# Moving the raw weight loads of the first batch from the GpSimd queue to the SyncE queue

### What does this kernel compute?

```python
def reference(x, ctx_1024, ...):                 # x 16x512x512, ctx 16x77x512, float32
    x = x + xattn(layernorm(x), ctx_1024, w_sim, b_sim, W_qv, b_qv)
    x = x + ffn(layernorm(x), W1, b1, theta, w_real, w_imag, W2, b2)

def xattn(hc, hq, ...):
    Sim = (hc @ w1)[:, :, None] + (hq @ w2)[:, None, :] + einsum('bid,bjd->bij', hc * w3, hq) + b_sim
    hq_hat = softmax(Sim, axis=2) @ hq
    hc_bar = einsum('bi,bid->bd', softmax(max(Sim, axis=2)), hc)[:, None, :]
    return concatenate([hc, hq_hat, hc * hq_hat, hc * hc_bar]) @ W_qv + b_qv     # W_qv 2048x512

def ffn(x, ...):                                  # W1 512x2048, W2 2048x512
    hidden = x @ W1 + b1
    imag = w_imag * sin(theta + hidden * 0.1)
    q = hidden + (cos(theta) * w_real + sin(theta) * w_imag) * imag * 0.1
    return relu(q) @ W2 + b2
```

### Which lines change?

The two functions that issue the raw loads, and their calls, go from the GpSimd program to the SyncE program, between the stores that are there. The first two W1 slices are now loaded after the whole opening of SyncE's program. In a step, the load of W1 slice `f + 2` stands ahead of the store of slice `f + 1`, and the load of tile `p + 1` ahead of the store of tile `p`. The separate semaphores of the GpSimd loads (`w_fetched`) go; the cast waits for a higher count on `w_raw_in`.

```diff
--- before.py
+++ after.py
@@ -182,7 +182,7 @@
         c_tr = sem("c_tr"); c_thi = sem("c_thi"); c_tlo = sem("c_tlo"); c_g = sem("c_g")
         c_mm = sem("c_mm"); c_copy = sem("c_copy"); c_out = sem("c_out")
         ag1 = sem("ag1"); ag2 = sem("ag2"); va1 = sem("va1"); va2 = sem("va2")
-        w_raw_in = [sem(f"w_raw_in{i}") for i in range(2)]; w_fetched = [sem(f"w_fetched{i}") for i in range(2)]; w1_raw_in = [sem(f"w1_raw_in{i}") for i in range(2)]
+        w_raw_in = [sem(f"w_raw_in{i}") for i in range(2)]; w1_raw_in = [sem(f"w1_raw_in{i}") for i in range(2)]
         w_in = [sem(f"w_in{i}") for i in range(NW2)]; w_st = [sem(f"w_st{i}") for i in range(NW2)]
         w1_in = [sem(f"w1_in{i}") for i in range(NW1)]; w1_st = [sem(f"w1_st{i}") for i in range(NW1)]
         w_hi = sem("w_hi"); w_lo = sem("w_lo")
@@ -407,6 +407,12 @@
                 stack_load(n, hq_raw, hq_tail, ctx_flat, ctx_in)
                 stack_load(n, hqw_raw, hqw_tail, hqw_dram, ctx_in)
 
+            def raw_tile_load(p):
+
+                need(sp, w_lo, count_of(0, p) - 1)
+                src = tile_source(p, False, w2_dram, [wqv_dram[2, :, c] for c in range(C)])
+                sp.dma_start(w_raw[:, p % 2], src).then_inc(w_raw_in[p % 2], 16)
+
             def tile_store(p):
                 sp.wait_ge(w_lo, count_of(0, p) + 1)
                 sp.dma_start(tile_source(p, False, w2x_dram, wqx_dram),
@@ -416,6 +422,10 @@
             def first_tile_load(c):
                 need(sp, w_lo, c - 1)
                 sp.dma_start(w_raw[:, c % 2], wqv_dram[2, :, c]).then_inc(w_raw_in[c % 2], 16)
+
+            def raw_w1_load(f):
+                need(sp, w1_lo, f - 1)
+                sp.dma_start(w1_raw[:, f % 2], w1_dram[:, :, f * P:(f + 1) * P]).then_inc(w1_raw_in[f % 2], 16)
 
             def w1_store(f):
                 sp.wait_ge(w1_lo, f + 1)
@@ -477,22 +487,29 @@
                              ).then_inc(out_stored, 16)
 
             def attention_first():
-                pass
+                raw_w1_load(0)
+                raw_w1_load(1)
 
             def body(b, par, first, last):
                 n, pn = b + 1, 1 - par
                 for f in range(FT):
                     if f == 0 and first:
                         w1_store(0)
-                    if f == 0 and not last:
-                        ctx_load(n)
+                        raw_tile_load(0)
                     if first and f in (1, 3):
                         for k in range(GAP + f - 1, GAP + f + 1):
                             product_out(k)
-                    if first and f < FT - 1:
+                    if f == 0 and not last:
+                        ctx_load(n)
+                    if first and f < FT - 2:
+                        raw_w1_load(f + 2)
+                        w1_store(f + 1)
+                    if first and f == FT - 2:
                         w1_store(f + 1)
                     if first:
                         for p in splits(f, last):
+                            if p + 1 < STREAM:
+                                raw_tile_load(p + 1)
                             tile_store(p)
                     if f == 4 and not first:
                         store(b - 1, pn)
@@ -856,7 +873,7 @@
 
             def tile_high(p):
                 s = slot_of(p)
-                sc.wait_ge(w_fetched[p % 2], 16 * (p // 2 + 1))
+                sc.wait_ge(w_raw_in[p % 2], 16 * (C // 2 + p // 2 + 1))
                 wait_left(sc, 0, p, False)
                 need(sc, w_st[s], 16 * (p // NW2))
                 nc.scalar.copy(ws[:, s, 0], w_raw[:, p % 2]).then_inc(w_hi, 1)
@@ -1539,19 +1556,7 @@
                 po.wait_ge(ready, count)
                 po.tensor_tensor(r[:, t0:t1], v[:, t0:t1], mhalf[:, t0:t1], ALU.pow).then_inc(done, 1)
 
-            def raw_tile_load(p):
-
-                need(po, w_lo, count_of(0, p) - 1)
-                src = tile_source(p, False, w2_dram, [wqv_dram[2, :, c] for c in range(C)])
-                po.dma_start(w_raw[:, p % 2], src).then_inc(w_fetched[p % 2], 16)
-
-            def raw_w1_load(f):
-                need(po, w1_lo, f - 1)
-                po.dma_start(w1_raw[:, f % 2], w1_dram[:, :, f * P:(f + 1) * P]).then_inc(w1_raw_in[f % 2], 16)
-
             def attention_first():
-                raw_w1_load(0)
-                raw_w1_load(1)
                 first_rstd(vareps_x, rstd_x, 0, RT, va1, 1, rs1)
                 deviation_first(1)
                 first_rstd(vareps, rstd, 0, 2, va2, 1, rs2)
@@ -1561,14 +1566,6 @@
                 n, pn = b + 1, 1 - par
                 for f in range(FT):
                     g = FT * b + f
-                    if first and f == 0:
-                        raw_tile_load(0)
-                    if first and f < FT - 2:
-                        raw_w1_load(f + 2)
-                    if first:
-                        for p in splits(f, last):
-                            if p + 1 < STREAM:
-                                raw_tile_load(p + 1)
                     weights(b, f, first, last)
                     if last:
                         continue
```

### What did one profiled run look like?

The page is one execution under the profiler, slowest core; times in us unless marked ns, Lnnn a source line. Parts: engine busy times, 40 slices in busy tenths (PEclk is TensorE's granted clock), DMA queues, the critical chain, the costliest instruction groups (busy, mean ns, idle before and its releaser), DMA issues.

```text
span 2045.6 us, 25249 instructions
## 1 busy us (share of the span) xinstructions
PE 1987.0 (97%) x9057; PEld 1629.4 (80%) x9057; DVE 1357.1 (66%) x2406; ACT 965.6 (47%) x1669; POOL 399.2 (20%) x826
## 2 busy tenths in 40 slices
PE   6888899999999999999999999999999999999999
PEld 4667688888888888888888888888888888888887
DVE  5667576776757667576676757677675766757554
ACT  6374363544536355453635536354453635445343
POOL 0121221212222121221211222121222212121110
PEclk9899999999999999999999999999999999999999
DMA  8256675747657475674747667574765747566473
GB/s 258 93 200 210 224 250 150 226 140 214 205 160 236 132 230 159 189 229 140 241 125 229 183 172 236 150 224 137 221 197 161 236 136 229 157 183 216 137 211 124
DMA packets 136275, 386.22 MB, mean 189 GB/s; under 512 B 24976, under 2 KB 26328, under 8 KB 136152
## 3 DMA queue, kind: packets, MB, share of 16 engines
q0 software_dynamic: 80064, 290.49, 47.5%
q1 hardware_dynamic: 56088, 94.13, 14.2%
HBM read 343.81 MB, written 40.76 MB: 188 GB/s over the span
## 4 chain that ended last, share of the span: by engine, by line
PE 69%; DVE 16%; ACT 7%; issue 5%; DMA 2%; POOL 1%; SPq 0%; DVEq 0%; ACTq 0%; POOLq 0%
PE acc L522 13%; PE acc L524 13%; PE acc L523 13%; PE hid L524 8%; PE hid L522 8%; PE hid L523 8%; DVE ph L1166 3%; DVE h L1156 3%; PE mis L624 3%; ACT act L886 2%; DVE st_x L1055 2%; DVE kk L1164 2%; DVE tmp_w L1218 1%; DMA w_raw<-in_L_ffn_W 1%; ACT ph L877 1%
## 5 line engine op out<-in xcount | busy, mean ns | idle before, releaser
L522 PE MATMUL hid<-T,w1s 128*128 128x512 f32 x1024 | 404.4, 395 | 5.8 <-DVE ws L1045 4.1
L522 PE MATMUL acc<-ws,act 128*128 128x512 f32 x1024 | 404.8, 395 | 2.7 <-DVE ws L1045 1.6
L524 PE MATMUL hid<-T,w1s 128*128 128x512 f32 x1024 | 400.5, 391 | 0.0
L523 PE MATMUL hid<-T,w1s 128*128 128x512 f32 x1024 | 400.1, 391 | 0.0
L524 PE MATMUL acc<-ws,act 128*128 128x512 f32 x1024 | 399.5, 390 | 0.0
L523 PE MATMUL acc<-ws,act 128*128 128x512 f32 x1024 | 399.4, 390 | 0.0
L877 ACT ACTIVATE ph<-hid,hbias 128x512 f32<-128x512 f32 x256 | 176.0, 687 | 399.8 <-PE hid L524 399.8
L886 ACT ACTIVATE act<-h 128x512 fp32r<-128x512 f32 x256 | 161.9, 632 | 390.1 <-DVE h L1156 368.9
L1170 DVE SCALAR_TENSOR_TENSOR act<-h,act 128x512 fp32r<-128x512 f32 x256 | 177.3, 693 | 198.3 <-ACT act L886 198.3
L1164 DVE TENSOR_SCALAR kk<-ph 128x512 f32<-128x512 f32 x256 | 108.8, 425 | 280.5 <-ACT ph L877 280.5
L1496 POOL DMA_DIRECT2D ws<-w2x_dram x240 | 127.7, 532 | 748.6 <-PE acc L524 732.9
(11 more groups left out here) (166 smaller groups left out, 2764.8 us busy)
## 6 DMA issues: line engine op xcount, KB each, us to landing
w1s<-w1x_dram POOLq DMA_DIRECT2D x240, 512.0 KB, 4.2
ws<-w2x_dram POOLq DMA_DIRECT2D x240, 512.0 KB, 3.9
ws<-wqx_dram POOLq DMA_DIRECT2D x56, 512.0 KB, 4.2
xin<-in_x SPq DMA_DIRECT2D x15, 1024.0 KB, 6.9
X<-in_x SPq DMA_DIRECT2D x15, 1024.0 KB, 8.3
out_x<-X SPq DMA_DIRECT2D x15, 1024.0 KB, 4.5
w_raw<-in_L_ffn_W POOLq DMA_DIRECT2D x32, 256.0 KB, 6.1
w1x_dram<-w1s SPq DMA_DIRECT2D x16, 512.0 KB, 5.8
```

The costliest lines, as they stand in the source:

```text
L522: pe.matmul(dst, w_hi, m_hi, start=start, stop=False)
L523: pe.matmul(dst, w_hi, m_lo, start=False, stop=False)
L524: mm = pe.matmul(dst, w_lo, m_hi, start=False, stop=stop)
```

### How fast was the old version?

| | before |
|---|---|
| median of 3 runs | 2048.38 us (2047.39 to 2050.02) |
| profiled execution | 2047.39 us, span 2045.6 us |
| TensorE (PE) busy | 97% |
| VectorE (DVE), ScalarE (ACT), GpSimd (POOL) busy | 66%, 47%, 20% |
| software queue (GpSimd's issues) | 290.49 MB |
| hardware queue (SyncE's issues) | 94.13 MB |
| PE busy in 100 to 200 us, in 200 to 260 us, in 260 to 380 us | 86.1, 49.9, 119.7 us |

### What did the forecast say?

TensorE, busy 97%, was taken to bound the kernel, except in batch 0, paced by ScalarE and VectorE. Late W1 loads +18 us and slice 14 -4 us gave +14 us: 2062 us, range 2045 to 2078.

### Faster or slower?

Slower: a run takes 0.73% more time than it did.

| | before | after |
|---|---|---|
| median | 2049.2 us (2047.39 to 2051.88, 4 runs) | 2064.56 us (2063.52 to 2064.68, 4 runs) |
| profiled execution, span | 2047.39 us, 2045.6 us | 2065.42 us, 2063.6 us |
| software queue, hardware queue | 290.49 MB, 94.13 MB | 281.05 MB, 103.57 MB |
| VectorE and ScalarE busy | 1357.1 us, 965.6 us | 1356.5 us, 966.6 us |

The ratio after to before is 1.0073, 95% interval 1.0055 to 1.0090: slower by 15.4 us. VectorE and ScalarE do the same work; 9.44 MB of loads went from one queue to the other. The two profiled spans are 18.0 us apart, more than the medians, as the execution traced before was the fastest of its four and the one traced after lies just above its four. What differs is mostly time in which engines wait, and it lies in batch 0.

What follows compares the result with a forecast made beforehand.

Steps and rivals of the forecast that it cites:

- TensorE bounds the kernel, but not batch 0: Whole span: TensorE is busy 97%; only in batch 0, where raw weights are loaded, do ScalarE and VectorE set the pace.
- The loop closes and costs 2.3 us a slice: Batch 0, W1 slices: cast, low part, store, next load, next cast; 9.8 us a slice estimated, against 7.5 before.
- The 5.8 us: Batch 0 on SyncE's queue: time that a W1 load behind a 512 KB store was taken to add.
- Eight slices for +18 us: Batch 0: 8 W1 slices at 2.3 us each, nearly all reaching the end as later batches have no TensorE slack.
- Giving back 4 us at slice 14: Batch 0: SyncE's load avoids GpSimd's variance steps and the 10.13 us cast wait; TensorE's queued work limits it to -4 us.
- The other side: Batch 0: loads land in 3 us, TensorE's lead hides lateness, slice 14's wait returns; about 2041 us, faster given 0.17.
- The 3 us: Slice 14 in batch 0, 215.98 to 219.13: the landing time the rival assumed for loads on SyncE's queue.

### Why was the prediction right, and where its terms were luck?

The forecast was 2062 us in a range of 2045 to 2078, most likely slower; the measured time is 2064.56 us against 2049.2 before, ratio 1.0073 (1.0055 to 1.0090). In what follows a slice is one of the 16 pieces of 128 columns of W1, loaded raw, cast by ScalarE (its high part) and completed by VectorE (its low part); a tile is such a piece of W2 or W_qv.

**The main cause.** On SyncE the raw load of a W1 slice comes after the store of a weight tile, and SyncE waits at that store until the tile's low part is ready. The load, whose own condition has long been met, leaves late; ScalarE, which works in order, waits for it at the cast, and behind the cast stand the relu and then the low parts that end in the next store. TensorE in the end waits for the late low parts: 12.0 us at W1 slices, where it had waited 1.7. With the W1 load issued one step earlier, ahead of that store, and everything else kept on SyncE, the kernel took 2040.86 us in place of 2064.56. With the W1 loads alone back on GpSimd it took 2045.87 us. With all loads on GpSimd's queue but held until the same tile was done, it took 2078.55 us: the late issue costs the time on either queue.

**TensorE bounds the kernel, but not batch 0.** Right. From TensorE's first product of slice 15 to the end of the span it is 2045.6 - 247.0 = 1798.6 us before and 2063.6 - 264.3 = 1799.3 us after. The 17.3 us that TensorE has lost by then are carried to the end.

**The loop closes and costs 2.3 us a slice.** The prediction had up to 12 us a slice, from 6.4 us between cast and store and 5.8 us for a load behind a 512 KB store, and took 9.8 us as an estimate between that and the 7.5 us of before. The trace shows 9.9 us from slice 5 to slice 12: on average 4.9 us from cast to store and 5.0 us from store to next cast. The loop is the mechanism as forecast; that 9.8 hits 9.9 is partly luck. One of the seven steps, that to slice 9, took 13.4 us, as its load left behind a 1024 KB load; the other six took 9.3 us on average. The 5.8 us were the median landing of GpSimd's loads before the change, not of loads behind a store, and nothing was given for how much less VectorE work the other slices have.

**Eight slices for +18 us.** Close, by terms that were not right one by one. From slice 5 to slice 12 there are seven steps, and they made the casts 16.6 us later. Another 6.1 us came earlier, at slice 4, which the prediction did not count: its cast comes at 124.89 us in place of 118.36, as its load leaves behind the first tile store and behind a 1024 KB load of the next input rows, and takes 7.4 us. So the cast of slice 12 is 23.3 us late. But what counts is TensorE, and there the delay stops growing at slice 10: its first product comes at 193.68 us in place of 174.24, which is 19.4 us, and at slice 12 it is 19.6 us. TensorE has queued work by then; before the change it reached slice 12 at 217.84 us, 37.9 us after the cast. The term of 18 us measured 19.4, or 20.3 from TensorE's start on slice 0, which came 0.9 us earlier than before.

**Giving back 4 us at slice 14.** The cast of slice 14 waited 10.13 us before, since GpSimd issued the load behind its variance steps. On SyncE it waits 3.70 us, and from slice 13 to slice 15 the casts take 23.99 us in place of 31.98: 8.0 us back. The argument that TensorE's queued work would swallow a good part of this holds. TensorE's delay falls only from 19.6 us at slice 12 to 17.3 us at slice 15, so about 2.3 us are given back where 4 were forecast. Two other kernels say the same. With the W1 loads alone on GpSimd the cast of slice 14 came at 215.91 us after a wait of 9.44 us; with all loads on SyncE and the W1 loads a step earlier it came at 206.97 us without a wait. That is 8.9 us earlier, but the times are only 5.0 us apart, and 1.0 us of that is there already at TensorE's slice 0.

**A part that the prediction left out.** TensorE did not only wait longer, it also ran slower. After the idle 6.73 us before slice 9 its products took 0.63 us each, where before and after that stretch most take 0.39; from 176 to 192 us the mean granted clock was 0.61, most of it at the lower level of 1.2 GHz. Over the span the same 9057 products kept it busy for 5.0 us more (1992.0 against 1987.0 us), and it was idle for 13.0 us more (71.6 against 58.6 us). Together these are the 18.0 us between the two profiled spans.

**The other side.** The prediction's strongest rival was about 2041 us, if the loads landed in 3 us and TensorE's lead hid the late issue. The 3 us were taken from a load on GpSimd's queue. Landing did become quicker on SyncE's (4.4 us against 6.1), which agrees with what the Trainium skill says under "DMA: Bandwidth & Descriptors", section "Issuing engine by pattern", that the hardware path of SyncE is generally the faster one. It does not hold for each stretch: with the W1 loads alone on GpSimd, its loads landed in a median 3.7 us from 100 to 270 us, and the tile loads on SyncE's queue in 4.9 us. The quicker landing was not enough: ScalarE waited 55.3 us at the W1 casts in place of 24.2 (from 80 to 300 us). The 2041 us are real, but they belong to the kernel with the load moved ahead of the store (2040.86 us).

**Left open.** With only the tile loads back on GpSimd the kernel took 2069.57 us, some 5 us more than with all loads on SyncE. That the two loads disturb each other when they leave at the same time was not tested.

### What carries over to other kernels?

When a transfer is moved to another engine's queue, look first at what that engine waits for just ahead of it in its program: a load that is free to go stands behind every store that is not. Issue prefetches ahead of the waits of the same step, and give them a step of lead; here that one move was worth 22 to 24 us, while the choice of queue without it was worth nothing for the tile loads and a loss of some 22 us for the W1 loads alone. Size such a delay on the engine that bounds the kernel: the casts on ScalarE were 24.3 us late at the worst, TensorE 19.6. In the trace the sign is a load whose issue follows within half a microsecond on a store that its engine had waited for, and a consumer that waits for the load.

### What did the runs show of the hardware?

The same 256 KB loads landed in a median 6.1 us when all of them left from GpSimd's queue and in 4.4 us when all left from SyncE's, although the stores of 512 KB leave on the latter. This is not the queue alone, as the times of issue differ too: with the W1 loads on GpSimd and the tile loads on SyncE, in one execution, the medians were 5.1 and 4.8 us, and from 100 to 270 us 3.7 us for GpSimd's and 4.9 us for SyncE's. With all loads on GpSimd but held until the tile was done, 5.3 to 5.6 us went from issue to the cast in slices 6 to 8, where with all loads on SyncE it was 5.4, 3.8 and 3.9 us. I had expected that a load directly behind a 512 KB store would need about 5.8 us; in the changed kernel it took, from issue to cast, 3.6 to 4.5 us in eight of the slices 5 to 14 and 5.4 us in one, and more than 7 us where a 1024 KB load stood between the two (slices 4 and 9) and for slice 15, ahead of which two stores and a load had just left.

TensorE's products took 0.63 us each after it had stood idle for 6.73 us (mean granted clock 0.61 from 176 to 192 us), and 0.39 us each from 196 to 204 us (mean granted clock 1.00 from 200 to 220 us).
